# The low part of the rotated queries, from GpSimd to VectorE, in a hand-ordered attention pipeline

## The chip, the core and the metric

One core of a Trainium2 chip runs the whole program. The metric is the device time of one execution in microseconds (us), the median of several runs. Engines are named as the profile names them: PE is TensorE (PEld its weight loads), DVE is VectorE, ACT is ScalarE, POOL is GpSimd, SP is the engine that issues the DMAs.

## The reference, cut to what matters

A model of two layers runs on one sequence of 1024 tokens of width 512, in float32. The first layer's attention and gated feed-forward come first, then the second layer's attention and a linear layer with low-rank additions. The change lies in the second layer's attention, which is this (32 heads, query and key of 128 plain and 64 rotated numbers):

```
q_lat = rmsnorm(hidden_states @ q_a_w, q_a_norm_w)
q = (q_lat @ q_b_w).reshape(b, s, H, QKD).transpose(0, 2, 1, 3)
q_nope, q_pe = (q[..., :NOPE], q[..., NOPE:])
...
q_pe = rope_interleaved(q_pe, pos)
k_pe = rope_interleaved(k_pe[:, None, :, :], pos)
scores = (einsum(q_nope, k_nope) + einsum(q_pe, k_pe)) * QKD ** (-0.5)
...
scores = jnp.where(mask[:, None], scores, -jnp.inf)
attn = jax.nn.softmax(scores, axis=-1)
out = jnp.einsum('bhqk,bhkd->bqhd', attn, v).reshape(b, s, H * VD)
return out @ o_w
```

`mask` is causal and keeps the 128 keys per query that an indexer chose.

## The kernel before, in words

Everything that TensorE multiplies is held as a high part in a 32-bit format of fewer mantissa bits and a low part, the difference to the full number. A product is three matmuls (`mm3`, lines 296 to 298): high by low, low by high, high by high.

The program works through the first layer, the projections and the indexer of the second, and then the 32 heads in 16 pairs. This last stage is `head_period`, written once for each of TensorE, VectorE, ScalarE and GpSimd. There is no scheduler: four strings, `PE_ORDER`, `DVE_ORDER`, `ACT_ORDER` and `POOL_ORDER`, give for each engine the order of its steps in one period. A period serves pair p; a step with a + belongs already to pair p+1. The stage runs the periods from -1 to 15, and in the first and the last the steps of pairs that do not exist are left out. The engines meet through semaphores only, each step waiting for the counts that it needs. A step is a letter and a number:

- Q0 to Q3: the queries of head i//2, 512 tokens each. TensorE multiplies (five matmuls, with lines 1457 and 1458); VectorE turns the result by the tables of cosines and sines in three multiplications (lines 1133 to 1135) into two halves of `rop`; GpSimd adds the halves (step G, line 572); ScalarE rounds the sum to the high part `qc_h` (step R, line 809); and GpSimd takes the low part `qc_l`, the sum less its high part (also called R there, line 578). The four tiles of `rop` and `qc_l` are 128x512.
- S0 to S15: scores of head i//8 and query tile t = i%8, on (t+1)*128 keys. TensorE multiplies; VectorE adds the mask and takes the minimum (scores are negated; line 1109); ScalarE takes the exponentials and their sum (line 787); VectorE takes the reciprocals of two sums (step C0 to C7, line 1115); GpSimd multiplies by them (line 568). Every fourth S waits for one tile of `qc_l`.
- T0 to T23: the softmax, at most four tiles of 128x128 at once, is transposed by TensorE (line 1420), its high part taken by ScalarE (line 793), its low part by VectorE (line 1121).
- V0 to V3: the softmax times the latent values (TensorE, lines 1439 and 1440), evicted by ScalarE (line 801) and VectorE (line 1127), split by W0 and W1 (ScalarE line 805, GpSimd line 583).
- Y0 to Y3: the output projection of two pairs (TensorE), added to `x` by VectorE (line 1097).

T20 and T21 belong to S14, T22 and T23 to S15, T0 and T1 to S0 and S1. V3 needs all of T16 to T23. A T on TensorE waits for VectorE's part of the T two before it, since two PSUM banks serve them in turn; an S waits for VectorE's S two before it. Q and Y write the PSUM banks in `Q_BANKS` and `Y_BANKS`, some of which S and T use as well, and the waits written out in the Q, S, V and Y branches of TensorE's loop (`reach(...)`) keep them apart.

Of the kernel before, what the change touches and what calls it, by code (L numbers as in the profile page):

```python
# [76 lines left out]
DVE_ORDER = """C4 S10 T8 Q0+ T9 T10 S11 T11 V0 S12 T12 C5 S13 Q1+ C6 T13 V1 T14 S14 T15 S15 T16 T17 C7 S0+ T18 T19 S1+ V2
    T20 T21 S2+ C0+ S3+ T22 T23 Q2+ C1+ T0+ Q3+ S4+ V3 T1+ S5+ S6+ C2+ S7+ T2+ T3+ C3+ Y0 T4+ Y1 T5+ Y2 S8+ T6+
    T7+ S9+ Y3"""
ACT_ORDER = """T10 T11 V0 T12 R0+ S11 S12 S13 T13 V1 T14 T15 S14 T16 T17 S15 T18 V2 T19 R1+ T20 T21 S0+ S1+ T22 W0 T23 S2+  # L80
    S3+ T0+ V3 T1+ R2+ W1 S4+ S5+ T2+ S6+ T3+ S7+ T4+ R3+ T5+ T6+ S8+ T7+ S9+ T8+ S10+ T9+"""
# [1454 lines left out]
```

## Time and profile before

| | us |
|---|---|
| median of 3 runs | 1640.26 |
| lowest and highest run | 1638.69, 1640.75 |
| the profiled execution's own time | 1638.64 |
| span of its profile | 1636.8 |
| head stage in that span, from the first Q0 on TensorE to its last output product | 888.15 to 1592.67 |

The span is what the profile saw between the program's first and last instruction; the execution's own time is 1.8 us longer. Matmuls are pipelined and their ends are modelled, so TensorE reads as almost always busy in the head stage; what it really waits is read from the starts of its matmuls.

### The profile page before, as it was taken

How to read it: one execution, taken by the hardware profiler on the slowest of the kernel's cores; microseconds unless marked ns; L12 is line 12 of the kernel's file. 1: busy time of each engine (PE TensorE's matmuls, PEld its weight loads, DVE VectorE, ACT ScalarE, POOL GpSimd, SP SyncE). 2: the span in 40 equal slices, each digit the busy share in tenths (PEclk: the TensorE clock that was granted, in tenths of full speed). 3: DMA queues.
4: the chain of work that ended last, by engine and by line, in shares of the span. 5: the costliest groups of instructions: out<-in, count | busy, mean ns of one | idle time of the engine just before them, and what ended most of it. 6: DMA issues, size and time to landing. Idle time of an engine off the chain costs nothing.

```text
span 1636.8 us, 21239 instructions
## 1 busy us (share of the span) xinstructions
PE 1402.2 (86%) x7118; PEld 1124.8 (69%) x7118; DVE 1217.0 (74%) x2366; ACT 823.8 (50%) x1742; POOL 548.5 (34%) x539
## 2 busy tenths in 40 slices
PE   2765999999855999888822899999999999999986
PEld 1653788788753888555521778888888888888865
DVE  5545655555545776999996798888888888888864
ACT  3674323222121655544410676666666676666641
POOL 3432000000000112333220455555555555555522
PEclk9976899999966999987865899999999999999998
DMA  6552000000010113566511000000000000000011
GB/s 213 169 167 76 1 0 1 0 1 1 13 60 13 32 40 88 187 209 190 186 74 35 25 12 25 25 25 25 25 25 25 25 25 23 15 14 24 14 71 52
DMA packets 75419, 91.40 MB, mean 56 GB/s; under 512 B 11568, under 2 KB 50992, under 8 KB 74800
## 3 DMA queue, kind: packets, MB, share of 16 engines
q1 hardware_dynamic: 75312, 90.04, 17.4%
q8 instruction: 59, 0.97, 0.2%
q14 instruction: 48, 0.39, 0.1%
HBM read 71.14 MB, written 18.87 MB: 55 GB/s over the span
## 4 chain that ended last, share of the span: by engine, by line
PE 63%; DVE 21%; DVEq 2%; ACT 2%; issue 2%; DMA 0%; POOL 0%; POOLq 0%; SPq 0%; ACTq 0%
PE ps L296 15%; PE ps L298 14%; PE ps L297 14%; PE ps L1420 7%; DVE acc L1072 5%; DVE top L1068 4%; PE ps L1440 3%; PE ps L1439 3%; PE ps L1246 2%; DVE rop L1135 1%; DVE xn_l L1121 1%; PE ps L1458 1%; PE ps L1457 1%; DVEq L1069 1%; DVE rop L1134 1%
## 5 line engine op out<-in xcount | busy, mean ns | idle before, releaser
L568 POOL TENSOR_SCALAR pm<-pm,smx 128x128 f32<-128x128 f32 (+7 forms) x256 | 190.9, 755 | 215.6 <-DVE smx L1115 215.6
L787 ACT ACTIVATE pm<-pm,smx 128x128 f32<-128x128 f32 (+7 forms) x256 | 197.3, 774 | 37.7 <-DVE smx L1109 36.1
L1109 DVE CUSTOM_DVE_ANT_0 pm<-ps,mbias 128x128 f32<-128x128 f32 (+7 forms) x256 | 191.5, 753 | 30.7 <-PE ps L298 15.6
L1420 PE MATMUL ps<-ident,pm 128*128 128x128 f32 x1152 | 172.1, 276 | 8.1 <-DVE xn_l L1121 4.1
L793 ACT ACTIVATE xn_h<-ps 128x512 fp32r<-128x512 f32 (+3 forms) x256 | 127.9, 512 | 92.3 <-PE ps L1420 89.9
L1121 DVE TENSOR_TENSOR xn_l<-ps,xn_h 128x512 fp32r<-128x512 f32 (+3 forms) x256 | 144.7, 588 | 27.1 <-ACT xn_h L793 25.9
L1420 PEld LDWEIGHTS ps<-ident,pm 128*128 128x128 f32 x1152 | 133.4, 141 | 27.8 <-issue 9.9
L296 PE MATMUL ps<-latT_l,qc_h 128*128 128x512 f32 (+3 forms) x384 | 143.2, 373 | 4.6 <-DVE rop L1135 3.6
L298 PE MATMUL ps<-latT_h,qc_h 128*128 128x512 f32 (+3 forms) x384 | 134.5, 350 | 0.0
L297 PE MATMUL ps<-latT_h,qc_l 128*128 128x512 f32 (+3 forms) x384 | 133.7, 348 | 0.0
L1061 DVE SCALAR_TENSOR_TENSOR acc<-relu,iw,acc 128x640 f32<-128x640 f32 (+4 forms) x112 | 104.7, 957 | 19.4 <-ACT relu L725 19.2
L572 POOL TENSOR_TENSOR rop<-rop 128x512 f32<-128x512 f32 x64 | 82.8, 1294 | 102.2 <-DVE rop L1135 102.2
L725 ACT ACTIVATE relu<-ps 128x640 f32<-128x640 f32 (+4 forms) x112 | 76.9, 701 | 68.5 <-DVE acc L1061 47.5
L948 DVE TENSOR_TENSOR wc_l<-ps,wc_h 128x512 fp32r<-128x512 f32 x84 | 57.9, 689 | 70.8 <-ACT wc_h L667 70.3
L667 ACT ACTIVATE wc_h<-ps 128x512 fp32r<-128x512 f32 x84 | 47.6, 597 | 124.1 <-PE ps L1246 124.1
L509 POOL MEMSET mbias<- 128x128 bf16 x1 | 0.2, 205 | 298.8 <-DVEq L287 298.8
L522 POOL TENSOR_TENSOR iwq_l<-xn_t,iwq_h 128x512 fp32r<-128x512 f32 x32 | 41.0, 1282 | 168.8 <-ACT iwq_h L716 168.6
L1439 PE MATMUL ps<-xn_l,v 128*128 128x512 f32 (+3 forms) x256 | 92.8, 367 | 2.0 <-DVE xn_l L1121 2.0
L296 PE MATMUL ps<-xn_l,wc_h 128*128 128x512 f32 x224 | 93.9, 419 | 0.0
L1072 DVE MATCH_REPLACE8 acc<-top,acc 128x640 f32<-128x640 f32 (+4 forms) x112 | 89.4, 809 | 0.0
L297 PE MATMUL ps<-xn_h,wc_l 128*128 128x512 f32 x224 | 89.1, 398 | 0.0
L298 PE MATMUL ps<-xn_h,wc_h 128*128 128x512 f32 x224 | 89.0, 398 | 0.0
(244 smaller groups left out, 3849.1 us busy)
## 6 DMA issues: line engine op xcount, KB each, us to landing
xn_t<-in_L_attn_idx_wq_w SPq DMA_DIRECT2D x32, 256.0 KB, 3.2
ow_raw<-in_L_attn_o_w SPq DMA_DIRECT2D x16, 512.0 KB, 4.0
wuvo<-pr_hl SPq DMA_DIRECT2D x16, 512.0 KB, 3.4
base<-in_L_ffn_mean_w SPq DMA_DIRECT2D x28, 256.0 KB, 3.0
wring<-in_L_ffn_w SPq DMA_DIRECT2D x24, 256.0 KB, 3.7
wq<-pr_hl SPq DMA_DIRECT2D x16, 256.0 KB, 2.1
wuvo_h<-wuvo SPq DMA_DIRECT2D x16, 256.0 KB, 2.7
wuvo_l<-wuvo SPq DMA_DIRECT2D x16, 256.0 KB, 3.0
```

The costliest lines, as they stand in the source:

```text
L296: pe.matmul(dst, lh, rl, start=start, stop=False)
L297: pe.matmul(dst, ll, rh, start=False, stop=False)
L298: return pe.matmul(dst, lh, rh, start=False, stop=stop)
L568: pool.tensor_scalar(pm[:, i % 4, 0:w], pm[:, i % 4, 0:w], smx[:, 32 + i:33 + i], 0.0, ALU.mult, ALU.add).then_inc(hd_p, 1)
L787: act.activation(pm[:, i % 4, 0:w], pm[:, i % 4, 0:w], ACT.Exp, bias=smx[:, i:i + 1], scale=-1.0, accum_out=smx[:, 16 + i:17 + i]).then_in ...
L793: act.activation(dst[:, 4 * c:4 * c + nk, tile(tq % 4)], ps[:, 4 + i % 2, 0:nk * P].rearrange("p (k s) -> p k s", k=nk), COPY).then_inc(hd ...
L1061: dve.scalar_tensor_tensor(at, relu[:, slot, 0:w], iw[:, t, ds(head, 1)], at, ALU.mult, ALU.add)\
L1072: dve.match_replace(at, top8[:, k, :], at, TAKEN)
L1109: dve.tensor_tensor_reduce(out=pm[:, i % 4, 0:w], in0=two_banks(2 * (i % 2), w), in1=mbias[:, TRI[t]:TRI[t + 1]], scale=1.0, scalar=3.0 * BIG,
L1121: dve.tensor_tensor(dl[at], ps[:, 4 + i % 2, 0:nk * P].rearrange("p (k s) -> p k s", k=nk), f(dh[at]), ALU.subtract).then_inc(hd_lo, 1)
L1420: done = pe.transpose(ps[:, 4 + i % 2, tile(k)], pm[:, tq % 4, tile(4 * c + k)], ident[:])
L1439: pe.matmul(ps[:, 6, q], v, pl[:, k, q], start=k == 0, stop=False)
```

## The change

GpSimd's step R, the subtraction that makes `qc_l`, is taken out of `POOL_ORDER` and becomes step L of VectorE: the same operation with the same operands, wait and signal. All four orders are written anew, and the tables of PSUM banks for Q and Y; the waits that protect the banks follow. Of the orders the diff shows TensorE's and GpSimd's, whole:

```diff
-PE_ORDER = """T9 Q0+ S11 T10 V0 S12 T11 Q1+ T12 S13 T13 V1 T14 S14 T15 S15 T16 T17 V2 S0+ T18 T19 S1+ Q2+ T20 T21 S2+ S3+
-    T22 T23 Q3+ S4+ T0+ V3 T1+ T2+ S5+ S6+ T3+ S7+ Y0 Y1 T4+ T5+ Y2 S8+ S9+ T6+ T7+ Y3 S10+ T8+"""
+PE_ORDER = """T9 T10 V0 T11 S10 S11 T12 Q0+ S12 T13 Q1+ S13 T14 V1 T15 S14 T16 S15 T17 Q2+ T18 V2 Q3+ T19 S0+ S1+ T20 T21
+    S2+ S3+ T22 T23 S4+ T0+ T1+ V3 S5+ S6+ T2+ T3+ S7+ Y0 T4+ Y1 T5+ S8+ T6+ Y2 T7+ S9+ T8+ Y3"""
...
-POOL_ORDER = """S8 S9 G0+ S10 S11 S12 R0+ G1+ S13 S14 S15 R1+ S0+ S1+ W0 S2+ G2+ S3+ W1 G3+ S4+ S5+ R2+ S6+ R3+ S7+"""
+POOL_ORDER = """S8 S9 S10 G0+ S11 S12 S13 G1+ S14 S15 G2+ S0+ S1+ W0 G3+ S2+ S3+ W1 S4+ S5+ S6+ S7+"""
...
-Q_BANKS = (7, 7, 7, 3)
-Y_BANKS = (7, 6, 3, 6)
+Q_BANKS = (3, 7, 1, 3)
+Y_BANKS = (7, 1, 3, 1)
...
-                    elif kind == "R":
-                        h, n = divmod(i, 2)
-                        c = slice(512 * n, 512 * n + 512)
-                        pool.wait_ge(hd_qhi, 4 * p + i + 1)
-                        pool.tensor_tensor(qc_l[p % 2][:, h, c], rop[:, i % 2, 0, :], f(qc_h[p % 2][:, h, c]),
-                                           ALU.subtract).then_inc(hd_qlo, 1)
...
+                    elif kind == "L":
+                        h, n = divmod(i, 2)
+                        c = slice(512 * n, 512 * n + 512)
+                        dve.wait_ge(hd_qhi, 4 * p + i + 1)
+                        dve.tensor_tensor(qc_l[p % 2][:, h, c], rop[:, i % 2, 0, :], f(qc_h[p % 2][:, h, c]),
+                                          ALU.subtract).then_inc(hd_qlo, 1)
...
-                            reach(pe, hd_rc, 4 * p + 1)
-                        elif i == 2:
-                            reach(pe, hd_rc, 4 * p + 2)
+                        elif i == 2:
+                            reach(pe, hd_max, 16 * (p - 1) + 15)
```

VectorE in the middle of a period, from the turning of Q2 to T22 and T23. The names are `rop` for the turned queries, `smx` for the sums and reciprocals, `pm` for the scores, `pTa_l` and `xn_l` for the low part of the transposed softmax (`xn_l` also serves as that buffer), `ol_f` for V. Before, from Q2 to V3:

```order
L1133 TENSOR_TENSOR rop<-ps,cosq 128x512
L1134 TENSOR_TENSOR rop<-ps,sinq 64x512
L1135 TENSOR_TENSOR rop<-ps,sinq 64x512
L1115 RECIPROCAL smx<-smx 128x2
L1121 TENSOR_TENSOR pTa_l<-ps,pTa_h 128x128
L1133 TENSOR_TENSOR rop<-ps,cosq 128x512
L1134 TENSOR_TENSOR rop<-ps,sinq 64x512
L1135 TENSOR_TENSOR rop<-ps,sinq 64x512
L1109 ISA pm,smx<-ps,mbias 128x640
L1109 ISA smx 128x1
L1127 TENSOR_TENSOR ol_f<-ps,ol_f 64x512
```

and now, from L1 to T22 and T23:

```order
L1134 TENSOR_TENSOR qc_l<-rop,qc_h 128x512
L1115 TENSOR_TENSOR xn_l<-ps,xn_h 128x2x128
L1103 ISA pm,smx<-ps,mbias 128x128
L1103 ISA smx 128x1
L1103 ISA pm,smx<-ps,mbias 128x256
L1103 ISA smx 128x1
L1115 TENSOR_TENSOR xn_l<-ps,xn_h 128x4x128
L1115 TENSOR_TENSOR xn_l<-ps,xn_h 128x3x128
L1121 TENSOR_TENSOR ol_f<-ps,ol_f 64x512
L1109 RECIPROCAL smx<-smx 128x2
L1103 ISA pm,smx<-ps,mbias 128x384
L1115 TENSOR_TENSOR xn_l<-ps,xn_h 128x4x128 x2
```

Before, Q2 and Q3 stand close together behind T22 and T23; now Q2 stands ahead of L1 and of the whole chain T20, T21, V2, C0, S2, T22, T23, and Q3 behind it.

TensorE from T22 and T23 (the eight transposes) to the head of V3. Before, from the end of Q3 on, which stood right behind those eight:

```order
L1457 MATMUL ps<-latT_h,wq_l 128x512
L1458 MATMUL ps<-latT_h,wq_h 128x512
L296 MATMUL ps<-latT_l,qc_h 128x512
L297 MATMUL ps<-latT_h,qc_l 128x512
L298 MATMUL ps<-latT_h,qc_h 128x512
L296 MATMUL ps<-latT_l,qc_h 128x128
L297 MATMUL ps<-latT_h,qc_l 128x128
L298 MATMUL ps<-latT_h,qc_h 128x128
L1420 MATMUL ps<-ident,pm 128x128
L1439 MATMUL ps<-xn_l,v 128x512
```

and now:

```order
L1427 MATMUL ps<-ident,pm 128x128 x8
L296 MATMUL ps<-latT_l,qc_h 128x512
L297 MATMUL ps<-latT_h,qc_l 128x512
L298 MATMUL ps<-latT_h,qc_h 128x512
L296 MATMUL ps<-latT_l,qc_h 128x128
L297 MATMUL ps<-latT_h,qc_l 128x128
L298 MATMUL ps<-latT_h,qc_h 128x128
L1427 MATMUL ps<-ident,pm 128x128 x3
L1446 MATMUL ps<-xn_l,v 128x512
```

Q3 is gone from between T23 and V3: only S4, T0 and T1 are left there.

TensorE at the start of the head stage, behind the first two Qs. Before, scores of the first pair follow:

```order
L1457 MATMUL ps<-latT_h,wq_l 128x512
L1458 MATMUL ps<-latT_h,wq_h 128x512
L296 MATMUL ps<-latT_l,qc_h 128x128
L297 MATMUL ps<-latT_h,qc_l 128x128
L298 MATMUL ps<-latT_h,qc_h 128x128
```

and now all four Qs come first (here the end of the second and the head of the third):

```order
L1467 MATMUL ps<-latT_h,wq_l 128x512
L1468 MATMUL ps<-latT_h,wq_h 128x512
L296 MATMUL ps<-latT_l,wq_h 128x512
L297 MATMUL ps<-latT_h,wq_l 128x512
L298 MATMUL ps<-latT_h,wq_h 128x512
```

The other instructions of the program keep their order, and SP's are the same.

## Rows read from the trace of the kernel before

**Rows 1.** The page: busy us, share of the span, instructions of each engine.

```profile
PE 1402.2 (86%) x7118; PEld 1124.8 (69%) x7118; DVE 1217.0 (74%) x2366; ACT 823.8 (50%) x1742; POOL 548.5 (34%) x539
```

**Rows 2.** Windows: stretch, length, busy PE, PEld, DVE, ACT, POOL, granted clock, DMA.

```profile
890.00:897.00 7.00, 4.30 (x8) 1.72 (x7) 2.41 (x4) 0.63 (x1) 2.55 (x2) 0.50 0.27 84
1100.00:1200.00 100.00, 99.62 (x563) 81.89 (x561) 88.28 (x202) 70.06 (x161) 58.59 (x63) 1.00 0.07 21
```

**Rows 3.** Timeline of TensorE: start, duration; S0 of pairs 2 and 15.

```profile
981.03 0.28 PE L296 MATMUL ps<-latT_l,qc_h 128*128 128x128 f32 x1
...
1531.95 0.28 PE L296 MATMUL ps<-latT_l,qc_h 128*128 128x128 f32 x1
```

**Rows 4.** Timeline of TensorE within one period.

```profile
1150.94 0.27 PE L298 MATMUL ps<-latT_h,qc_h 128*128 128x128 f32 x1
1151.18 0.84 PE L1420 MATMUL ps<-ident,pm 128*128 128x128 f32 x6
1151.78 0.36 PE L296 MATMUL ps<-latT_l,qc_h 128*128 128x256 f32 x1
...
1155.06 0.39 PE L296 MATMUL ps<-latT_l,qc_h 128*128 128x512 f32 x1
...
1155.88 1.07 PE L1420 MATMUL ps<-ident,pm 128*128 128x128 f32 x8
...
1158.34 0.40 PE L296 MATMUL ps<-latT_l,qc_h 128*128 128x512 f32 x1
...
1159.32 0.30 PE L1420 MATMUL ps<-ident,pm 128*128 128x128 f32 x1
...
1162.54 0.73 PE L1420 MATMUL ps<-ident,pm 128*128 128x128 f32 x5
1163.42 0.47 PE L296 MATMUL ps<-latT_l,qc_h 128*128 128x512 f32 x1 [0.15 <-DVE rop L1135]
```

**Rows 5.** VectorE's groups, shapes apart: count, busy us, mean ns, idle before.

```profile
L1121 DVE TENSOR_TENSOR xn_l<-ps,xn_h 128x512 fp32r<-128x512 f32 x160 | 108.9, 688 | 20.5 <-ACT xn_h L793 19.8
...
L970 DVE TENSOR_TENSOR hT_l<-hf,hT_h 128x512 fp32r<-128x512 f32 x28 | 19.4, 692 | 19.6 <-ACT hT_h L682 19.6
...
L1109 DVE CUSTOM_DVE_ANT_0 pm<-ps,mbias 128x384 f32<-128x384 f32 x32 | 17.7, 553 | 3.8 <-PE ps L298 3.5
L1121 DVE TENSOR_TENSOR xn_l<-ps,xn_h 128x384 fp32r<-128x384 f32 x32 | 17.7, 553 | 1.0 <-ACT xn_h L793 0.5
```

**Rows 6.** GpSimd's groups, shapes apart.

```profile
L578 POOL TENSOR_TENSOR qc_l<-rop,qc_h 128x512 fp32r<-128x512 f32 x64 | 82.7, 1293 | 5.1 <-ACT qc_h L809 5.1
...
L568 POOL TENSOR_SCALAR pm<-pm,smx 128x896 f32<-128x896 f32 x32 | 32.9, 1029 | 29.2 <-DVE smx L1115 29.2
```

**Rows 7.** ScalarE's group of transposes, 900 to 1600 us.

```profile
L793 ACT ACTIVATE xn_h<-ps 128x512 fp32r<-128x512 f32 x160 | 95.1, 594 | 91.9 <-PE ps L1420 89.9
```

**Rows 8.** Timeline of VectorE in that period: two T back to back; end of Q3.

```profile
1157.60 1.28 DVE L1121 TENSOR_TENSOR xn_l<-ps,xn_h 128x512 fp32r<-128x512 f32 x2
...
1162.59 0.68 DVE L1135 TENSOR_TENSOR rop<-ps,sinq 64x512 f32<-64x512 f32 x1
```

**Rows 9.** Timeline near 17 us: VectorE with two SBUF operands beside GpSimd.

```profile
16.73 2.54 POOL L504 TENSOR_TENSOR wring<-wring,base 128x512 f32<-128x512 f32 x2
...
17.32 0.70 DVE L833 TENSOR_TENSOR rs_tmp<-rs_out 128x8 f32<-128x8 f32 x1
18.09 1.20 DVE L835 TENSOR_TENSOR rs_tmp<-rs_tmp,rs_var 128x8 f32<-128x8 f32 x1
```

**Rows 10.** Timeline of TensorE at the start of the head stage.

```profile
888.15 0.77 PE L296 MATMUL ps<-latT_l,wq_h 128*128 128x512 f32 x1 [58.14 <-DMA wq_h<-wq]
...
893.56 0.77 PE L296 MATMUL ps<-latT_l,wq_h 128*128 128x512 f32 x1 [2.35 <-DVE rop L1135]
...
896.97 0.47 PE L296 MATMUL ps<-latT_l,qc_h 128*128 128x128 f32 x1 [0.35 <-POOL qc_l L578]
...
909.50 0.47 PE L296 MATMUL ps<-latT_l,qc_h 128*128 128x512 f32 x1 [1.20 <-DVE rop L1135]
```

More of the change, by code:

```diff
@@ L65 @@
              "S0 S1 S2 T0 S3 T1 S4 T2 S5 T3 S6 O0 T4 Y0 Y1 S7 Y2 T5 Y3 T6 T7 O1 Y4 Y5 Y6 Y7".split()]
-PE_ORDER = """T9 Q0+ S11 T10 V0 S12 T11 Q1+ T12 S13 T13 V1 T14 S14 T15 S15 T16 T17 V2 S0+ T18 T19 S1+ Q2+ T20 T21 S2+ S3+
-    T22 T23 Q3+ S4+ T0+ V3 T1+ T2+ S5+ S6+ T3+ S7+ Y0 Y1 T4+ T5+ Y2 S8+ S9+ T6+ T7+ Y3 S10+ T8+"""
[L77 to L81, printed above, removed]
-POOL_ORDER = """S8 S9 G0+ S10 S11 S12 R0+ G1+ S13 S14 S15 R1+ S0+ S1+ W0 S2+ G2+ S3+ W1 G3+ S4+ S5+ R2+ S6+ R3+ S7+"""
+PE_ORDER = """T9 T10 V0 T11 S10 S11 T12 Q0+ S12 T13 Q1+ S13 T14 V1 T15 S14 T16 S15 T17 Q2+ T18 V2 Q3+ T19 S0+ S1+ T20 T21
+    S2+ S3+ T22 T23 S4+ T0+ T1+ V3 S5+ S6+ T2+ T3+ S7+ Y0 T4+ Y1 T5+ S8+ T6+ Y2 T7+ S9+ T8+ Y3"""
+DVE_ORDER = """T12 S11 Q0+ C5 V0 S12 T13 S13 Q1+ C6 L0+ T14 V1 T15 S14 T16 S15 Q2+ C7 T17 T18 L1+ T19 S0+ S1+ T20 T21 V2
+    C0+ S2+ T22 T23 Q3+ T0+ S3+ T1+ S4+ C1+ V3 S5+ S6+ T2+ C2+ S7+ T3+ L2+ T4+ C3+ S8+ T5+ Y0 T6+ Y1 T7+ L3+ T8+
+    Y2 S9+ T9+ T10+ Y3 C4+ S10+ T11+"""
+ACT_ORDER = """S8 S9 V0 T11 T12 S10 S11 T13 S12 R0+ S13 T14 V1 T15 T16 S14 S15 T17 T18 R1+ V2 T19 T20 T21 S0+ S1+ T22 T23
+    T0+ W0 S2+ T1+ S3+ V3 S4+ R2+ W1 T2+ S5+ R3+ T3+ S6+ T4+ S7+ T5+ T6+ T7+ T8+ T9+ T10+"""
+POOL_ORDER = """S8 S9 S10 G0+ S11 S12 S13 G1+ S14 S15 G2+ S0+ S1+ W0 G3+ S2+ S3+ W1 S4+ S5+ S6+ S7+"""
 def steps(order, period):
@@ L1404, in head_period @@
                         reach(pe, hd_max, 16 * p + i - 1)
-                        if i == 5:
+                        if i == 4:
+                            reach(pe, hd_rc, 4 * p + 3)
+                        elif i == 5:
                             reach(pe, hd_rc, 4 * p + 4)
+                        elif i == 12:
+                            reach(pe, hd_x, 4 * (p - 1) + 4)
                         elif i == 13:
-                            reach(pe, hd_x, 4 * (p - 1) + 3)
+                            if p + 1 < PAIRS:
+                                reach(pe, hd_rc, 4 * (p + 1) + 1)
+                            else:
+                                reach(pe, hd_x, 4 * (p - 1) + 3)
                         for b in range(1 if t < 4 else 2):
@@ L1427, in head_period @@
                         if i == 0:
-                            reach(pe, hd_x, 4 * (p - 1) + 4)
+                            reach(pe, hd_of, 4 * (p - 1) + 4)
                         elif i == 1:
@@ L1445, in head_period @@
                         if i == 0:
+                            reach(pe, hd_x, 4 * (p - 2) + 3)
+                        elif i == 1:
                             reach(pe, hd_x, 4 * (p - 2) + 1)
-                        elif i == 1:
-                            reach(pe, hd_rc, 4 * p + 1)
                         elif i == 2:
-                            reach(pe, hd_rc, 4 * p + 2)
+                            reach(pe, hd_max, 16 * (p - 1) + 15)
                         elif i == 3:
-                            reach(pe, hd_max, 16 * (p - 1) + 16)
+                            if p > 0:
+                                reach(pe, hd_max, 16 * (p - 1) + 16)
+                            else:
+                                reach(pe, hd_rc, 4 * p + 1)
                         w, c, bank = slice(h * P, h * P + P), slice(512 * n, 512 * n + 512), Q_BANKS[i]
@@ L1465, in head_period @@
                             if p + 1 < PAIRS:
-                                reach(pe, hd_rc, 4 * (p + 1) + 3)
+                                reach(pe, hd_rc, 4 * (p + 1) + 2)
                             else:
@@ L1469, in head_period @@
                         elif i == 1:
-                            reach(pe, hd_of, 4 * p + 4)
+                            reach(pe, hd_max, min(16 * (p + 1) + 7, 16 * PAIRS))
                         elif i == 2:
```

## The prediction

> **What bounds the kernel now.** The page gives TensorE 86% of the span and VectorE 74% [rows 1], but that is a mean over stages. The change touches only the head stage, so I read the windows there: in the stretch from 1100 to 1200 us TensorE is busy 99.6, VectorE 88.3 and GpSimd 58.6 us in 100, at the full clock [rows 2]. Next the timeline, for the period: the same step (S0) stands at 981.03 us in pair 2 and at 1531.95 us in pair 15, so thirteen periods take 550.92 us and one takes 42.38 [rows 3].
>
> Then, how much of a period TensorE merely waits. Its modelled ends hide that; its starts show it. The last matmul of S0 is followed after 0.24 us, although 128 columns need only about 0.10 (six transposes from 1151.18 to 1151.78); and the five transposes of T1 and T2 take 0.88 us up to S5 where five times 0.10 would do [rows 4]. That is 0.5 us of waiting; S3's 0.82 us from 1155.06 to 1155.88 holds another 0.1, and small ones are spread over the rest. I take 0.8 us, so TensorE's own work in a period is about 41.6 us (between 41.4 and 41.9). The kernel is bound by TensorE's queue, with a chain of other engines that holds it up by some 2% of a period.
>
> **The change, part by part.**
>
> *The subtraction.* GpSimd loses four operations of 1.29 us per pair [rows 6], 5.2 us of a period in which it was busy for 58.6%: it was not the bound, so this by itself gives nothing. VectorE gains four. The nearest operation with both inputs and the output in SBUF at this size takes 0.692 us [rows 5]; two T of 0.688 run back to back in 1.28 us, so a joint saves 0.08 us [rows 8], and four L cost 4 x 0.61 = 2.4 us per period. VectorE's idle share is 11.7% of 42.4 us, 5.0 us; the L fit in and leave it at about 94%. Were none of it hidden, 15 x 2.4 = 37 us would be added; that end I exclude as long as VectorE still has idle time in the period. The cover is thin: every wait of TensorE on VectorE is now more likely to be late.
>
> *The new order, steady state.* Which wait now ends last is worked out from the order. With Q3 gone from between T23 and V3, TensorE has only S4, T0 and T1 there, while T23's low part, which V3 and T1 need, comes at the end of a run on VectorE: T20, T21, V2, C0, S2, T22, T23. S4 waits for S2 in the middle of that run. So there is a cycle: TensorE from T1 through V3, the rest of the period and on to T20; ScalarE's T20; VectorE's run; and back to T1. Its length:
> - TensorE's part is the period's own work less what lies between T20 and T1, that is T21, S2, S3, T22, T23, S4, T0. Twelve transposes at 0.10 are 1.2; S4 is 0.98 (1158.34 to 1159.32); S3 is at most 0.82 with its wait (1155.06 to 1155.88), I take 0.72 [rows 4]; S2, at three quarters of its columns, 0.54. Together 3.45, and 41.6 - 3.45 = 38.15.
> - From the last transpose of T20 until it is written about 0.2 (six transposes show 0.84 where the next step starts after 0.60) [rows 4]. ScalarE's part is 0.59 [rows 7].
> - VectorE: T20, V2, T22, T23 at 0.69 (V2 has the same width), T21 and S2 at 0.55 [rows 5], C0 about 0.15: 4.0, less six joints at 0.08, 3.55. Back to TensorE 0.15, as from the end of Q3 at 1162.59 + 0.68 to S5 at 1163.42 [rows 4, 8].
>
> Sum 38.15 + 0.2 + 0.59 + 3.55 + 0.15 = 42.64, against 42.38 now: +0.26 us. With the bounds of TensorE's own work it runs from 42.4 to 42.9. Over the 15 periods from the first pair to the last that is +4 us (0 to +8). The old cycle (S15 on TensorE, then S15, T16, T18 and on to Q3 on VectorE, then S5) is broken up, and this one of about the same length takes its place.
>
> *The start of the stage.* Before, Q1 waits 2.35 us for VectorE to read the one bank it shares with Q0, and Q2 and Q3 come between the scores; S5 of the first pair starts at 909.50 us after 1.20 us of waiting for Q3 [rows 10]. Now Q0, Q1 and Q2 have banks of their own. At half clock, which this stretch has [rows 2], a Q takes TensorE about 2.8 us (888.15 + 4 x 2.8 = 899.4 for the start of S0, 2.4 later than the 896.97 of before [rows 10]). But VectorE then turns Q2 in the time before the first scores, when it has nothing else, and only Q3 (three operations of 0.69, 2.1 us) stands between S2 and S3. From S0 at 899.4: S0 and S1 on VectorE to 900.7, the first exponentials to about 902.5, C0 and S2 to 903.3, Q3 to 905.4, S3 to 906.0, S5 at 906.1. That is 3.4 us earlier. I take -3.5 us, with bounds 0 (the later S0 eats it) and -6 (TensorE also leaves half clock sooner).
>
> *The end.* S10 moves from one period to the next, 0.5 us out of the start and into the end; the chain S15, C7, T20 to T23, V3, Y is as it was. 0, give or take 1.
>
> *Banks and waits.* The new waits of S13 on Q0's and of Q2 on S14's reading come to me as met with 0.1 to 0.4 us to spare in the same working: nothing, at the price of 15 x 0.1 where one is missed.
>
> **Sum.** +4 - 3.5 + 0 = +0.5 us, so 1639.1 us against the profiled execution's own 1638.64. That execution lies 1.6 us below the runs' median, 1640.26; I set the forecast between, at 1639.5 us. It is no change within the 0.2% (3.3 us) that a measurement of this kernel can tell.
>
> **The rivals.**
>
> *Faster: the chain does not bind.* If VectorE's run ends sooner than I sum (T20 read early by ScalarE, V2 and C0 cheaper than their rows, since seven prices and five hand-overs add up there), S4 and T1 find it done and the period falls towards 41.6: 15 x (42.38 - 41.6) = 11.7, with the start 15 us less, 1624 us. Half of it gives 1631. For it: the waits that the old order had are gone by construction. Against it: the run would have to be 0.8 to 1.0 us shorter than its 4.5 for that, and a third of this for the half.
>
> *Slower: GpSimd keeps VectorE out.* Near 17 us two GpSimd operations run from 16.73 for 2.54 us. A VectorE operation on 128x8 numbers with SBUF operands starts at 17.32 and takes 0.70 us, and ends where the first of the two ends; the next, at 18.09, takes 1.20 and ends where the second does [rows 9]. So such an operation stands still while GpSimd works. The L are the first of that kind in the head stage. L1 stands behind C7, T17 and T18, when GpSimd, released by C7, is in S14, 1.03 us long [rows 6]; it waits some 0.4 us, and then T20's wait for ScalarE hides that. That VectorE got in between the two operations of rows 9 says that it waits for one only. If GpSimd goes straight on into S15, L1 waits 1.1 us more, T19 to T20 can take up some 0.4 and 0.75 us a period is left: 15 x 0.75 = 11 us, 1650 us. It decides when S14 and S15 follow each other without a gap while L1 is waiting.
> The Trainium skill, "SBUF — State Buffer", section "Who interferes with whom", says that VectorE with two SBUF inputs and GpSimd reading SBUF exclude each other, and that the one that came second stands fully blocked until the first has finished. By that rule the L pay for each GpSimd operation they meet; the trace agrees (0.70 and 1.20 us for 128x8 numbers). It does not say who comes next when GpSimd has another operation ready, which is what the rival hangs on.
>
> That the change leaves everything as it was is no rival: all four orders differ.
>
> **How the numbers follow.** No change, within 1635 to 1645: chance 0.45; of it 0.35 within 0.2%, 0.05 beyond on each side. Faster, 1622 to 1635: 0.29. Slower, 1645 to 1655: 0.26, where another missed wait of TensorE counts as well. That makes faster 0.34, same 0.35, slower 0.31. Cases of both signs hold more than half; the forecast's own range is 1635 to 1645. The range reaches to 1626 (the better half of the faster rival left out) and to 1654.
>
> **What would show it.** In the new profile: a period of 42.4 to 42.9 us between S0 of one pair and the next; S4 on TensorE starting right behind VectorE's S2, and T1 behind T23; VectorE near 94 and GpSimd near 46 us in 100; L at 0.69 us, one of the four at 1.1 beside a GpSimd operation; S5 of the first pair some 3 us earlier than 909.5. Wrong would be: a period under 42.1 (the chain does not bind), an L of 2 us (GpSimd keeps on), or a wait of TensorE elsewhere, at Y0, T16 or S13.

## The result and the profile after

| | before | changed |
|---|---|---|
| median, us (11 runs each) | 1638.99 | 1642.65 |
| lowest and highest run | 1635.22, 1640.81 | 1639.81, 1646.47 |
| profiled execution, own time and span | 1638.64, 1636.8 | 1644.62, 1642.7 |

The ratio is 1.0026 with a 95% interval of 1.0016 to 1.0037: the change costs 3.7 us, 0.22% (2.6 to 6.1 us by the interval). It was forecast as no change.

The page's busy times of the changed kernel, beside [rows 1]; VectorE has 40 us more and GpSimd 68 less:

```profile
PE 1408.9 (86%) x7118; PEld 1129.9 (69%) x7118; DVE 1257.3 (77%) x2430; ACT 824.8 (50%) x1742; POOL 481.0 (29%) x475
```

The window from 1100 to 1200 us, columns as in [rows 2]: VectorE went from 88.3 to 93.6 in 100, GpSimd from 58.6 to 48.1, and TensorE, at 99.6 before, is busy 98.3 and so stands still for longer.

```profile
1100.00:1200.00 100.00, 98.26 (x554) 80.80 (x553) 93.62 (x206) 67.12 (x150) 48.13 (x52) 1.00 0.07 21
```

TensorE's timeline: S5 of the first pair, S0 of pair 2, S5 of pair 2, S0 of pair 15.

```profile
905.75 0.50 PE L296 MATMUL ps<-latT_l,qc_h 128*128 128x512 f32 x1 [1.08 <-DVE smx L1103]
...
984.44 0.30 PE L296 MATMUL ps<-latT_l,qc_h 128*128 128x128 f32 x1
...
993.83 0.44 PE L296 MATMUL ps<-latT_l,qc_h 128*128 128x512 f32 x1
...
1541.25 0.30 PE L296 MATMUL ps<-latT_l,qc_h 128*128 128x128 f32 x1
```

S5 of pair 2 in the kernel before:

```profile
993.79 0.47 PE L296 MATMUL ps<-latT_l,qc_h 128*128 128x512 f32 x1 [0.15 <-DVE rop L1135]
```

These five rows hold the whole difference of the two profiled executions. At S5 of the first pair the changed kernel is 3.75 us ahead (909.50 in [rows 10]); at S5 of pair 2 it is 0.04 us behind; from pair 2 to pair 15 it takes 1541.25 - 984.44 = 556.81 us against 550.92 [rows 3], 5.89 more; the rest of the program differs by 0.05. Sum 5.98, as the own times do. So the period is (556.81 / 13) 42.83 us, not 42.38, and in this pair of executions the earlier start is lost within two pairs.

These two executions differ by 5.98 us, the medians by 3.66: the changed kernel's profiled execution took 2.0 us more than its median, that of the kernel before 0.4 less. The period does not come out differently from one execution to the next: with the same steps from pair 2 on it is 42.83 here and 42.82 in e12 below, and 42.41 in both e9 and e13. So the scatter lies outside the steady state. In the prediction's own count of 15 periods the longer period costs 15 x 0.45 = 6.8 us; against the 3.66 of the medians that leaves -3.1 for the start and the end together (between -4.2 and -0.7 by the interval), against the 5.98 of the profiled pair -0.8.

Now one period. TensorE from T20 on (the row of seven transposes is T20 and T21, that of eight T22 and T23, that of three T0 and T1):

```profile
1156.64 0.95 PE L1427 MATMUL ps<-ident,pm 128*128 128x128 f32 x7
...
1158.75 1.06 PE L1427 MATMUL ps<-ident,pm 128*128 128x128 f32 x8
1160.68 0.47 PE L296 MATMUL ps<-latT_l,qc_h 128*128 128x512 f32 x1 [0.87 <-issue]
...
1161.74 0.60 PE L1427 MATMUL ps<-ident,pm 128*128 128x128 f32 x3
```

VectorE in the same stretch, from L1 to Q3 (T20 and T21, V2, C0, S2, T22 and T23 stand between):

```profile
1155.67 0.95 DVE L1134 TENSOR_TENSOR qc_l<-rop,qc_h 128x512 fp32r<-128x512 f32 x1
1156.57 0.42 DVE L1115 TENSOR_TENSOR xn_l<-ps,xn_h 128x256 fp32r<-128x256 f32 x1
...
1157.91 1.15 DVE L1115 TENSOR_TENSOR xn_l<-ps,xn_h 128x512 fp32r<-128x512 f32 x2 [0.37 <-ACT xn_h L787]
1159.09 0.69 DVE L1121 TENSOR_TENSOR ol_f<-ps,ol_f 64x512 f32<-64x512 f32 x1
1159.82 0.17 DVE L1109 RECIPROCAL smx<-smx 128x2 f32<-128x2 f32 x1
1160.02 0.56 DVE L1103 CUSTOM_DVE_ANT_0 pm<-ps,mbias 128x384 f32<-128x384 f32 x1
...
1160.50 1.28 DVE L1115 TENSOR_TENSOR xn_l<-ps,xn_h 128x512 fp32r<-128x512 f32 x2
1161.70 0.68 DVE L1127 TENSOR_TENSOR rop<-ps,cosq 128x512 f32<-128x512 f32 x1
```

TensorE waits in one place: S4 starts at 1160.68, 0.10 us after VectorE's S2 (1160.02 + 0.56). The row says "issue", but of the steps that S4 waits for S2 is the only one that ends so late (L1 ends at 1156.62). T1 starts at 1161.93, 0.15 us after T23 (1160.50 + 1.28). That is the cycle the prediction drew.

### The profile page after: what moved, and what is told of

Same layout as the page of the kernel before. It is cut to its first block, busy times and chain, and to the rows that moved or that the text cites. A ratio compares the mean times of both kernels' runs of the same rounds, so it can differ in the third digit from the quotient of the medians.

```text
span 1642.7 us, 21238 instructions
## 1 busy us (share of the span) xinstructions
PE 1408.9 (86%) x7118; PEld 1129.9 (69%) x7118; DVE 1257.3 (77%) x2430; ACT 824.8 (50%) x1742; POOL 481.0 (29%) x475
## 3 DMA queue, kind: packets, MB, share of 16 engines
q1 hardware_dynamic: 75312, 90.04, 17.4%
## 4 chain that ended last, share of the span: by engine, by line
PE 68%; DVE 15%; DVEq 2%; issue 2%; ACT 2%; POOL 0%; POOLq 0%; DMA 0%; SPq 0%; ACTq 0%
PE ps L296 15%; PE ps L298 15%; PE ps L297 15%; PE ps L1427 8%; DVE acc L1066 5%; PE ps L1447 4%; PE ps L1446 4%; DVE top L1062 4%; PE ps L1246 2%; PE ps L1468 2%; PE ps L1467 2%; DVEq L1063 1%; DVE acc L1055 1%; ACT relu L719 1%; DVE iqT_l L1042 1%
## 5 line engine op out<-in xcount | busy, mean ns | idle before, releaser
L568 POOL TENSOR_SCALAR pm<-pm,smx 128x128 f32<-128x128 f32 (+7 forms) x256 | 200.6, 795 | 317.5 <-DVE smx L1109 317.5
L1427 PE MATMUL ps<-ident,pm 128*128 128x128 f32 x1152 | 183.2, 279 | 6.7 <-DVE xn_l L1115 4.4
L1055 DVE SCALAR_TENSOR_TENSOR acc<-relu,iw,acc 128x640 f32<-128x640 f32 (+4 forms) x112 | 104.7, 958 | 20.1 <-ACT relu L719 17.7
L296 PEld LDWEIGHTS ps<-latT_l,qc_h 128*128 128x128 f32 x384 | 73.4, 191 | 26.0 <-issue 16.8
L522 POOL TENSOR_TENSOR iwq_l<-xn_t,iwq_h 128x512 fp32r<-128x512 f32 x32 | 41.1, 1284 | 171.1 <-ACT iwq_h L710 170.6
```

The source lines that it names most:

```text
L296: pe.matmul(dst, lh, rl, start=start, stop=False)
L1055: dve.scalar_tensor_tensor(at, relu[:, slot, 0:w], iw[:, t, ds(head, 1)], at, ALU.mult, ALU.add)\
L1427: done = pe.transpose(ps[:, 4 + i % 2, tile(k)], pm[:, tq % 4, tile(4 * c + k)], ident[:])
```

## The experiments

Two theories were set against the first, **chain** (the cycle around T20 sets the period): **busy** (VectorE's load is the cause) and **exclusion** (L keeps GpSimd out or is kept out). The period is always that between S0 of pair 2 and S0 of pair 15, divided by 13; of the three kernels with one run that alone is read. Each ratio is to runs of the kernel before taken in the same series; their medians lie between 1637.75 and 1638.99 us, so medians of different series compare to about 1 us.

| kernel | median, us (runs) | ratio to before, 95% interval | period, us |
|---|---|---|---|
| before | 1638.99 (11) | | 42.38 |
| changed | 1642.65 (11) | 1.0026, 1.0016 to 1.0037 | 42.83 |
| e1 low part on GpSimd | 1643.49 (11) | 1.0029, 1.0018 to 1.0040 | 42.82 |
| e2 old orders, low part on VectorE | 1649.01 (5) | 1.0058, 1.0046 to 1.0071 | 43.02 |
| e3 V2 before T20 | 1642.41 (11) | 1.0019, 1.0010 to 1.0028 | 42.76 |
| e5 V2 early, L1 late | 1648.57 (5) | 1.0051, 1.0037 to 1.0065 | 43.37 |
| e7 Q2 in bank 7 | 1645.16 (5) | 1.0045, 1.0031 to 1.0059 | 42.86 |
| e8 new orders, low part on GpSimd | 1630.06 (5) | 0.9952, 0.9939 to 0.9965 | 42.13 |
| e9 new orders, low part on VectorE | 1631.17 (5) | 0.9957, 0.9945 to 0.9970 | 42.41 |
| e10 T20 before S1 | 1642.76 (1) | | 42.64 |
| e11 Q3 behind T23 | 1647.37 (1) | | 43.03 |
| e12 first pair as e9 | 1640.94 (11) | 1.0018, 1.0009 to 1.0027 | 42.82 |
| e13 first pair as changed, rest as e9 | 1634.81 (12) | 0.9983, 0.9974 to 0.9992 | 42.41 |
| e14 S2 before C0 | 1639.41 (1) | | 42.71 |

### The engine or the order (e1, e2)

e1 takes the four L out of the changed `DVE_ORDER` and puts R back on GpSimd:

```diff
-POOL_ORDER = """S8 S9 S10 G0+ S11 S12 S13 G1+ S14 S15 G2+ ... S4+ S5+ S6+ S7+"""
+POOL_ORDER = """S8 S9 S10 G0+ S11 R0+ S12 S13 G1+ S14 S15 R1+ G2+ ... S4+ S5+ R2+ S6+ S7+ R3+"""
```

> The orders and banks of the changed kernel, with the subtraction back on GpSimd (four steps R of 1.29 us, put where GpSimd stands idle: before S12, after S15, after S5, after S7). Theory 'chain' (the period is set by T20 on TensorE, ScalarE's T20, VectorE's run T20 to T23, and S4 and T1 behind it): none of the four L lies in that run, so the period stays at 42.8 us (42.7 to 42.9), TensorE still waits some 0.9 us ahead of S4, and the time stays at that of the changed kernel, 1641 to 1644 us. Rival 'busy' (VectorE at 94 in 100 is itself the cause): taking 2.4 us per period off it gives the 0.4 us per period back, 42.4 us and about 1636. Rival 'exclusion' (L1 beside GpSimd's S14 and S15 costs the time): no L, no meeting, 42.4 us as well.

TensorE in e1: S0 of pair 2, S4 of pair 6, S0 of pair 15 (the line numbers are one higher than in the changed kernel).

```profile
986.39 0.31 PE L297 MATMUL ps<-latT_l,qc_h 128*128 128x128 f32 x1
...
1162.44 0.47 PE L297 MATMUL ps<-latT_l,qc_h 128*128 128x512 f32 x1 [0.87 <-issue]
...
1543.04 0.30 PE L297 MATMUL ps<-latT_l,qc_h 128*128 128x128 f32 x1
```

The period and the wait of 0.87 us are those of the changed kernel to a hundredth. Under the new orders VectorE's four L cost nothing: both rivals fall here, and what made the kernel slower are the orders (with the banks that go with them).

e2 is the other half, the old orders with the move alone:

```diff
-    ... T12 C5 S13 ... S2+ C0+ S3+ ... Y0 T4+ ... T8 Q0+ ...
+    ... T12 L0+ C5 S13 ... S2+ C0+ L1+ S3+ ... Y0 L2+ T4+ ... T8 L3 Q0+ ...
```

> The orders and banks of the kernel before, with only the subtraction moved to VectorE (L0 before C5, L1 before S3, L2 before T4, L3 before Q0, each just ahead of a gap that VectorE has there). Theory 'chain': what counts is where an L stands. L1 stands in the old run T20 to Q3 on which S5 waits, with 0.23 us of gap ahead of S3 to take up 0.61: some 0.4 us more per period, and L2 or L3 another 0 to 0.3: 42.7 to 43.1 us, 1644 to 1650 us. Rival 'busy': 2.4 us of work more on an engine with 5 us idle are either hidden wholly (42.4 us, 1639) or, if VectorE is the bound, come in full (44 us and more, 1665).

43.02 us and 1649 us, inside the expected span. There, with the L put at these places, the move costs 0.64 us a period. L1's place was the reason expected; but L2 also meets GpSimd there, in every period but the first, and takes 1.16 us. VectorE's L2 and GpSimd beside it:

```profile
1178.11 1.16 DVE L1134 TENSOR_TENSOR qc_l<-rop,qc_h 128x512 fp32r<-128x512 f32 x1
```

```profile
1177.70 2.56 POOL L568 TENSOR_SCALAR pm<-pm,smx 128x896 f32<-128x896 f32 x2 [1.02 <-DVE smx L1109]
```

How the 0.64 us divide between chain and exclusion was not measured. The new orders are therefore better than the old ones for a VectorE that has the L, and worse than the old ones with R on GpSimd.

### The run of VectorE (e3, e5, e10, e11, e14)

e3 takes V2 out of the run:

```diff
-... T19 S0+ S1+ T20 T21 V2 C0+ S2+ T22 T23 ...
+... T19 S0+ S1+ V2 T20 T21 C0+ S2+ T22 T23 ...
```

> The changed kernel with one step of VectorE moved: V2 stands before T20 (in the 0.38 us that VectorE waits there for ScalarE), no longer between T21 and C0. Theory 'chain': without V2 the run T20 to T23 is 0.83 us shorter, and begins 0.37 us later since V2 fills more than the gap: S4 and T1 come 0.46 us earlier, the period falls from 42.82 to 42.4 us (42.3 to 42.5), the time by 7 us to 1635 to 1637. Rivals 'busy' and 'exclusion': the work and the meetings are the same, 42.8 us and 1642.

A miss: 42.76 instead of 42.4. TensorE and then VectorE in e3 (the first row is T22 and T23, the second T1, the third VectorE's T22 and T23):

```profile
1159.37 1.07 PE L1427 MATMUL ps<-ident,pm 128*128 128x128 f32 x8 [0.32 <-DVE xn_l L1115]
...
1162.10 0.41 PE L1427 MATMUL ps<-ident,pm 128*128 128x128 f32 x2 [0.30 <-DVE xn_l L1115]
```

```profile
1160.67 1.29 DVE L1115 TENSOR_TENSOR xn_l<-ps,xn_h 128x512 fp32r<-128x512 f32 x2 [0.45 <-ACT xn_h L787]
```

S4 waits no more, but T22 does, 0.32 us, for VectorE's T20: two PSUM banks serve the T in turn, so T22 may not write before T20 is read. VectorE then idles 0.45 us until ScalarE has T22. Beside the run lies a second path of nearly its length: VectorE's T20, TensorE's T22, ScalarE's T22, VectorE's T22 and T23. What both have in common is when T20 begins. e10 moves only that:

```diff
-... S0+ S1+ T20 T21 S2+ ...
+... S0+ T20 S1+ T21 S2+ ...
```

> The changed kernel with TensorE's T20 one place earlier, ahead of S1. Theory 'chain around T20' (from T20 on TensorE by ScalarE to VectorE's T20, then both to TensorE's T22, which needs the bank, and along VectorE's run to S4 and T1): T20 starts 0.4 us earlier on TensorE, VectorE's S1 comes 0.25 later in turn, VectorE's T20 starts 0.2 us earlier and with it all that follows: period 42.65 us (42.6 to 42.7) against 42.83. Rival 'VectorE's run alone' (only its length counts, whoever starts it): 42.83 us.

42.64 us, as expected. e11 puts the Q3 whose absence the prediction blamed for S4's wait back on TensorE:

```diff
-... T18 V2 Q3+ T19 ... T22 T23 S4+ ...
+... T18 V2 T19 ... T22 T23 Q3+ S4+ ...
```

> The changed kernel with TensorE's Q3 back where it stood before, between T23 and S4, the other engines' orders as they are. If, as the prediction put it, the wait at S4 is there because Q3 has gone from that place, its 1.6 us fill the wait: S4 waits no more, period 41.9 to 42.4 us. Theory 'chain around T20': T19 now comes 1.6 us earlier and has to wait for VectorE's T17, which ends behind Q2; TensorE's work from T19 round to Q2 is 1.6 us longer, period 42.9 to 43.3 us.

43.03 us. T19 in e11, and then the last matmul of Q3 and the first of S4:

```profile
1156.17 0.44 PE L1427 MATMUL ps<-ident,pm 128*128 128x128 f32 x2 [0.91 <-DVE xn_l L1115]
```

```profile
1161.66 0.50 PE L1468 MATMUL ps<-latT_h,wq_h 128*128 128x512 f32 x1
1162.00 0.40 PE L296 MATMUL ps<-latT_l,qc_h 128*128 128x512 f32 x1
```

Q3 does fill the wait at S4, as the first theory had it: S4 follows Q3 without idle time. But the wait has moved to T19, which stands 0.91 us for VectorE's T17, behind Q2, as the second theory had it, and the period is 0.20 us longer, not shorter.

In e5, V2 takes the place of L1 and L1 the gap ahead of T20:

```diff
-... T18 L1+ T19 S0+ S1+ T20 T21 V2 C0+ S2+ T22 T23 ...
+... T18 V2 T19 S0+ S1+ L1+ T20 T21 C0+ S2+ T22 T23 ...
```

> The changed kernel with two steps of VectorE moved: V2 right after T18, L1 after S1 in the gap before T20. Theory 'chain': the run T20 to T23 is 0.83 us shorter and begins only 0.1 us later, since L1 meets no S14 there and V2 fills the place of L1: S4 and T1 come 0.75 us earlier, period 42.05 us if nothing else binds (42.0 to 42.3), 1630 to 1634 us. Rival 'busy': 42.8 us, 1642. Rival 'exclusion': L1 now meets GpSimd's S15 and waits for its end, some 0.5 us later than it could start, and pushes T20: 42.5 us, 1638.

Here exclusion was right, and more strongly than it was priced: 43.37 us, not 42.5. VectorE's L1 in e5, and GpSimd's S14 with S15, then G2:

```profile
1157.44 1.54 DVE L1134 TENSOR_TENSOR qc_l<-rop,qc_h 128x512 fp32r<-128x512 f32 x1
```

```profile
1155.05 2.11 POOL L568 TENSOR_SCALAR pm<-pm,smx 128x896 f32<-128x896 f32 x2 [4.26 <-DVE smx L1109]
1157.14 1.29 POOL L572 TENSOR_TENSOR rop<-rop 128x512 f32<-128x512 f32 x1
```

L1 takes 1.54 us, not 0.68, and ends 0.55 us after G2 (1157.14 + 1.29 = 1158.43). The expectation counted S15 and left out G2 behind it. T20 on VectorE starts 3.05 us after TensorE's S0 there, 1.0 later than in the changed kernel.

e14 tests the size of the run. The joints into V2, from V2 to C0 and from C0 to S2 are +0.03 us in the changed kernel (T21 ends at 1159.06, V2 starts at 1159.09 and ends at 1159.78, C0 starts at 1159.82 and ends at 1159.99, S2 starts at 1160.02), where the prediction took -0.08 for all:

```diff
-... T20 T21 V2 C0+ S2+ T22 T23 ...
+... T20 T21 V2 S2+ C0+ T22 T23 ...
```

> The changed kernel with VectorE's C0 behind S2 instead of ahead of it (T20 T21 V2 S2 C0 T22 T23). The trace of the changed kernel has three joints of +0.03 us in that run, where others have -0.08: into V2 (which works on partitions 64 to 127), from V2 to C0, and from C0 to S2. The Trainium skill, 'VectorE: DVE Perf Modes', section 'Two Vector instructions with no wait between them', has an instruction wait for all before it if it starts in another quadrant of partitions than the last that read or wrote the same memory did. By that theory S2, the first after V2 to read PSUM, puts that right for all behind it: the joints from S2 to C0 and from C0 to T22 are -0.08, the run is 0.11 us shorter, the period 42.72 us (42.68 to 42.76). Rival 'the joint belongs to C' (a short step, whatever stands ahead of it): three joints of +0.03 again, the period stays at 42.83 us.

VectorE in e14, V2, S2, C0, T22 and T23:

```profile
1156.79 0.69 DVE L1121 TENSOR_TENSOR ol_f<-ps,ol_f 64x512 f32<-64x512 f32 x1
1157.51 0.56 DVE L1103 CUSTOM_DVE_ANT_0 pm<-ps,mbias 128x384 f32<-128x384 f32 x1
...
1157.99 0.16 DVE L1109 RECIPROCAL smx<-smx 128x2 f32<-128x2 f32 x1
1158.07 1.27 DVE L1115 TENSOR_TENSOR xn_l<-ps,xn_h 128x512 fp32r<-128x512 f32 x2
```

S2 still starts 0.03 us after V2 ends, but C0 now 0.08 us before S2 ends (1158.07) and T22 0.08 before C0 does. Period 42.71 us: 0.12 less, by swapping two neighbours. So the joint does not belong to C0, nor to a change between PSUM and SBUF as such: from S2 to C0 and from C0 to T22 there is the same change, and both overlap.

### The start (e7, e12, e13) and orders drawn up anew (e8, e9)

Granted clock (the third number from the end of a row, 1.00 for 2.4 GHz and 0.50 for 1.2 GHz) at the start of the head stage, before:

```profile
910.00:920.00 10.00, 8.00 (x33) 6.66 (x32) 6.02 (x15) 6.47 (x13) 5.08 (x6) 0.70 0.13 49
920.00:930.00 10.00, 9.24 (x51) 7.21 (x51) 7.33 (x19) 5.07 (x13) 4.22 (x5) 0.96 0.00 0
```

and in the changed kernel:

```profile
910.00:920.00 10.00, 6.92 (x32) 5.31 (x31) 7.14 (x18) 5.89 (x14) 3.78 (x4) 0.68 0.01 2
920.00:930.00 10.00, 10.00 (x44) 7.96 (x44) 6.32 (x16) 4.73 (x13) 1.99 (x4) 0.81 0.00 0
```

A mean of 0.70 is 6 us at 1.2 GHz and 4 at 2.4. Before, TensorE has (0.30 + 0.04) x 20 = 6.8 us at half clock in these 20 us, changed (0.32 + 0.19) x 20 = 10.2.

This difference of 3.4 us is not shown to come from the order. The steps of the first pair up to 930 us are the same, on every engine, in the changed kernel, in e3 and in e10 (V2 and T20, which those two move, first come behind 940 us), and the clock differs between these three as much:

| granted clock | 890 to 900 | 900 to 910 | 910 to 920 | 920 to 930 | us at 1.2 GHz |
|---|---|---|---|---|---|
| before | 0.50 | 0.81 | 0.70 | 0.96 | 20.6 |
| changed | 0.50 | 0.83 | 0.68 | 0.81 | 23.6 |
| e3 | 0.81 | 0.83 | 0.71 | 0.78 | 17.4 |
| e10 | 0.78 | 0.56 | 0.84 | 0.74 | 21.6 |

e3 from 890 us, e10 from 900 us:

```profile
890.00:900.00 10.00, 8.80 (x26) 4.73 (x25) 6.89 (x10) 1.65 (x3) 3.10 (x2) 0.81 0.33 101
```

```profile
900.00:910.00 10.00, 8.92 (x29) 7.09 (x30) 5.93 (x17) 4.32 (x13) 4.18 (x6) 0.56 0.24 68
```

Counted from the first Q0, S0 of the first pair comes after 11.0, 8.2 and 9.0 us in these three kernels, and S5 of pair 2 after 105.4, 104.7 and 106.9. One profile therefore gives the start no closer than 1 to 2 us.

e7 takes back the bank of Q2, and with it part of the earlier start:

```diff
-Q_BANKS = (3, 7, 1, 3)
+Q_BANKS = (3, 7, 7, 3)
```

> The changed kernel with Q2 of the rotated queries in bank 7 again, behind Q1 (waits of Q2 and Y0 set for it); the orders stay. In the steady state Q1 has long been read when Q2 comes, so the period should stay at 42.83 us. At the start Q2 waits for VectorE to read Q1: S0 of the first pair some 2.5 us later, S5 of the first pair near 908 us where the changed kernel has 905.75. Theory 'the start carries over' (what S5 of the first pair gains is kept to the end, as the prediction had it): the time goes up by 2 to 3 us, 1644 to 1646 us. Rival 'given back' (in the first two pairs TensorE's half clock and VectorE's full queue set the pace, so that an earlier S5 is only waited away): S5 of the third pair and the end move by less than 1 us, 1642 to 1644 us.

S5 of the first pair comes 18.9 us after the first Q0, 1.6 later than in the changed kernel (17.3), S5 of pair 2 1.7 later (107.1 against 105.4), and the median is 2.5 us higher. That speaks for a start that carries over, but does not settle it: the intervals of the two kernels overlap (1.0031 to 1.0059, 1.0016 to 1.0037), and e7's profiled execution took 1642.52 us, 2.1 less than the changed kernel's. From S0 of pair 15 to the end e7 takes 99.1 us, e12, with the same last pair, 99.0, and the changed kernel 101.5, so the end scatters by as much.

For e8 and e9 the orders were drawn up anew with the durations and latencies of these traces, under the changed kernel's banks and waits; e8 has R on GpSimd, e9 L on VectorE. e8's TensorE and VectorE around the cycle:

```diff
-PE  ... T18 V2 Q3+ T19 S0+ S1+ T20 T21 S2+ S3+ T22 T23 S4+ T0+ T1+ V3 ...
+PE  ... T18 Q2+ V2 S0+ T19 T20 Q3+ T21 T22 S1+ S2+ T23 S3+ S4+ T0+ T1+ V3 ...
-DVE ... T18 L1+ T19 S0+ S1+ T20 T21 V2 C0+ S2+ T22 T23 Q3+ T0+ S3+ ...
+DVE ... T18 C7 Q2+ T19 T20 V2 S0+ T21 S1+ S2+ C0+ T22 T23 Q3+ S3+ S4+ ...
```

> The changed kernel's banks and waits, the subtraction on GpSimd as in e1, and all four orders drawn up anew with the measured durations and latencies so that TensorE waits nowhere: V2 on VectorE before S0, T21 and T22 after Q3, S3 after T23 on TensorE, T12 to T18 in two's. Theory 'chain' (what sets the period is where steps stand in the cycle around T20 to T23, the engine of the subtraction does not matter): period 41.7 to 42.0 us, against 42.38 before and 42.83 in the changed kernel; 15 times 0.4 to 0.7 less than before, 1628 to 1633 us. Rival 'a wait only moves on' (as in e3, where S4's wait turned up at T22): 42.3 us and more, 1638 us and more.

> The same with the subtraction on VectorE: orders drawn up anew under the further rule that an L is put where GpSimd stands idle. Theory 'chain': the 2.4 us of L cost place in VectorE's queue, so that the best order found is 0.3 us per period above that of e8: 42.0 to 42.3 us, 1632 to 1637 us. Rival 'exclusion' (an L that meets a GpSimd operation stands until that ends): an L of 1.2 us or more in the profile, 42.8 us and more, 1642 us and more.

Both are faster than either kernel: e8 by 8.6 us and e9 by 7.5 us against the before of their own series (1638.63). e8's windows and S0 of pairs 2 and 15:

```profile
910.00:920.00 10.00, 7.32 (x47) 5.76 (x46) 7.03 (x18) 7.54 (x16) 5.91 (x7) 1.00 0.01 2
920.00:930.00 10.00, 10.00 (x53) 7.79 (x52) 9.28 (x22) 6.44 (x18) 4.02 (x6) 1.00 0.00 0
```

```profile
978.75 0.28 PE L296 MATMUL ps<-latT_l,qc_h 128*128 128x128 f32 x1
...
1526.38 0.28 PE L296 MATMUL ps<-latT_l,qc_h 128*128 128x128 f32 x1
```

and e9's windows:

```profile
910.00:920.00 10.00, 7.00 (x47) 5.61 (x47) 7.77 (x21) 7.61 (x18) 5.06 (x5) 1.00 0.01 2
920.00:930.00 10.00, 10.00 (x53) 7.74 (x52) 9.33 (x21) 6.16 (x16) 3.43 (x6) 1.00 0.00 0
```

e8's period is (1526.38 - 978.75) / 13 = 42.13 us, which is 0.25 x 13 = 3.3 us of its gain, and a little over the 41.7 to 42.0 expected. e9's, 42.41, is a little over that expected and no better than before: this order, with L on VectorE, does no more than make up for them. Its time is below the 1632 to 1637 us expected. What e9 gains it gains outside the steady state: no half clock from 905 us on, and S5 of pair 2 comes 99.5 us after the first Q0 (99.1 in e8), where the kernel before has 105.6 and the changed one 105.4 (S5 does not stand at the same place in all these orders, so this is a sign and no measure). The theory of the period says nothing of that. Two crossings separate the parts: the orders of the first pair (periods -1 and 0) from one kernel, the rest from the other, on all four engines alike.

```diff
-for kind, i, p in steps(PE_ORDER, period):
+for kind, i, p in steps(PE_ORDER if period > 0 else PE_FIRST, period):
```

> The changed kernel with the four orders of e9 for the first pair alone (periods -1 and 0), its own orders from then on. Theory 'clock at the start' (the changed order leaves TensorE at half clock for 10.2 us in the first pair, which e8 and e9 have not): no half clock between 905 and 940 us, S5 of the third pair some 100 us after the first Q0, where the changed kernel has 105.4, period 42.83 as there: 5 us less, 1636 to 1639 us. Rival 'steady state' (e8 and e9 gain by their period): nothing at the start, 1641 to 1644 us.

> The other way round: the changed kernel's orders for the first pair, those of e9 from then on. Theory 'clock at the start': half clock for some 10 us near 915 us as in the changed kernel, S5 of the third pair about 105 us after the first Q0, period 42.4: some 5 to 6 us above e9, 1636 to 1638 us. Rival 'steady state': as e9, 1630 to 1632 us.

The clock in e12 and then in e13:

```profile
910.00:920.00 10.00, 6.98 (x49) 5.96 (x49) 7.54 (x20) 7.30 (x18) 5.32 (x7) 1.00 0.01 2
920.00:930.00 10.00, 10.00 (x53) 7.79 (x52) 9.40 (x21) 5.92 (x15) 3.85 (x6) 1.00 0.00 0
```

```profile
910.00:920.00 10.00, 7.83 (x39) 5.95 (x36) 6.93 (x17) 6.78 (x15) 3.84 (x5) 0.76 0.01 2
920.00:930.00 10.00, 9.16 (x39) 7.65 (x39) 6.05 (x15) 5.22 (x14) 0.83 (x2) 0.72 0.00 0
```

Both periods came out as expected, and the half clock goes with the first pair's orders: none from 910 us on in e12, (0.24 + 0.28) x 20 = 10.4 us in e13. The times lie between the theories: with e9's first pair the changed kernel is 1.7 us faster, with e9's steady state 7.8, with both 11.5. The profiled execution of e12 is at the low end of its eleven (1637.1) and that of e13 at the high end of its twelve (1639.5), so one profile can't give the size. That e9's orders for the first pair help is shown by e9 against e13, whose intervals do not overlap; those of e12 and of the changed kernel do. By the medians their share of the 11.5 us lies between 1.7 (e12) and 3.7 (11.5 less e13's 7.8), and by the ratios to each series' own before between 1.3 and 4.3. Whether it is the clock that helps is not shown: these orders differ from the others in more than that.

## Why the prediction was wrong

**The bound and the cycle: right.** TensorE's queue, held up at one place of the cycle, S4 behind S2 and T1 behind T23, VectorE at 93.6 (94 forecast), GpSimd at 48 (46), the period inside 42.4 to 42.9. e10 and e14 hit the period of a single moved step to 0.01 us.

**The subtraction on VectorE: right, for these orders.** Nothing, as e1 shows. In the old orders it costs 0.64 us a period where e2 put it.

**The period: the mechanism right, a term too small.** In the prediction's own cut, measured from the rows above: from T20's start on TensorE to VectorE's T20 1157.91 - 1156.64 = 1.27 (0.43 + 0.2 + 0.59 = 1.22 forecast); VectorE's run 1161.78 - 1157.91 = 3.87 (3.55); to T1 0.15 (0.15); the rest 42.83 - 5.29 = 37.54 (38.15 - 0.43 = 37.72). The step that failed is the run: "4.0, less six joints at 0.08, 3.55". Three of its joints cost 0.11 us more than that each, 0.33 in all; TensorE's part was 0.18 too large and took back half. +0.26 forecast, +0.45 measured: over 13 periods 5.9 us instead of 3.4, over the prediction's 15 6.8 instead of 4. With 6.8 in its place the prediction's own sum gives 6.8 - 3.5 = +3.3 us, near the 3.66 of the medians; that the rest of the sum fits so well is partly luck, as the start below shows.

The three joints lie around V2, which works on partitions 64 to 127, its neighbours on all from 0. The Trainium skill has a rule for this on the page "VectorE: DVE Perf Modes", section "Two Vector instructions with no wait between them": an instruction is held until all earlier ones are done when it starts in another quadrant of 32 partitions than the last one that read, or wrote, the same memory. By it V2, C0 (SBUF) and S2 (the first to read PSUM again) are held, and no others in the run; the trace and e14 agree at 0.03 against -0.08 us a joint. The price was to be had: in [rows 8] two T overlap by 0.08, but no joint around V2 was read.

**Q3's absence: right for the wait, not for the time.** With Q3 back between T23 and S4 (e11) TensorE no longer waits at S4; it waits 0.91 us at T19 instead, in another cycle, through VectorE's Q2 and T17, and the period is longer still.

**The start: right where it was read, open as a gain.** S5 of the first pair at 905.75 (906.1 forecast). The -3.5 us were then counted to the end. In the profiled pair nothing of them was left at pair 2; by the medians start and end together still give -3.1, with an interval from -4.2 to -0.7. In the profiled pair 0.9 of the 3.8 us lost in two periods is the longer period; TensorE is also at half clock for 3.4 us more there, which halves its pace (up to 1.7 us), but three kernels with the same first steps differ by more than that (17.4 to 23.6 us). The kernel before also had a short period behind its first pair (41.1 us from S0 of pair 1 to that of pair 2, 1.2 under its own steady one, since the first pair's Y have half the matmuls), and the changed one, held by VectorE, gets 0.4 of that (42.4). These make at most 3.4 of the 3.8, and the division is worked out, not tested. The prediction named half clock as a gain only ("TensorE also leaves half clock sooner") and took one trace's clock for that of the kernel.

**The rivals.** *GpSimd keeps VectorE out* did not come, and the rows show why. GpSimd's S14 and S15, then G2, beside L1 of the same period in the changed kernel:

```profile
1155.07 2.55 POOL L568 TENSOR_SCALAR pm<-pm,smx 128x896 f32<-128x896 f32 x2 [4.27 <-DVE smx L1109]
1157.59 1.29 POOL L572 TENSOR_TENSOR rop<-rop 128x512 f32<-128x512 f32 x1
```

S15 follows S14 without a gap while L1 waits, the rival's condition, yet L1 takes 0.95 us and not 2: VectorE goes next and S15 stands (2.55 us for the two, 2.11 in e5, where L1 is elsewhere). L1's 0.3 us are covered by T20's wait for ScalarE, 0.37 us. *The chain does not bind* fell as well: with the run 0.83 us shorter (e3) the bank of T20 holds the period at nearly the same length.

**The end:** 0.05 us of difference in the profiled pair, as forecast; since executions with the same last pair differ there by up to 2.5 us (99.0 in e12, 101.5 in the changed kernel), so close a fit is luck.

## What to carry to other kernels

When a work item moves to another engine, price its new place in the order, not its microseconds: here the same four subtractions cost nothing in one order and 0.64 us a period in another. Add up a serial run joint by joint, and look in the trace at the joints of just those instructions, above all where partitions change. A gain at the start is read from several executions: where the granted clock differs between executions of the same steps, one profile of each kernel can hide or invent 2 us. And when a wait is taken away, look for the second path of the same length, here through two buffers used in turn.
